# Attention in eight steps of four heads, with other work moved between engines in the first two stages

### What is the reference?

```python
x = x + tanh(g_xattn[0]) * L0_xattn(layernorm(x), ...)   # long convolution of v*x2, weighted by x1
x = x + tanh(g_ffn[0])   * L0_ffn(layernorm(x), ...)     # 8 experts, top 2, and a shared one
x = x + tanh(g_xattn[1]) * L1_xattn(layernorm(x), mask, ctx, ...)
x = x + tanh(g_ffn[1])   * L1_ffn(layernorm(x), ...)     # 64 experts, top 6, and a shared one

def L1_xattn(x, mask, adapter):            # 32 heads of 8 channels
    q, k, v = rope(x @ Wq), rope(x @ Wk), x @ Wv
    w = softmax(q @ k.T / sqrt(8) + mask)
    a = tanh(gate) * softmax(q @ (adapter @ Wk).T / sqrt(8))
    return (w @ v + a @ (adapter @ Wv)) @ Wo
```

### What does the change do?

Attention: a step now covers one group of four heads, tokens and adapter together. Its scores fill two banks, one exponential of 128x1024 reads both, and there is no second pair of score banks, so the scores of a step wait for the exponential of the step before. The products with the values follow one step later. The pairs for the maxima stand at steps 0, 1, 2, 3, 4, 4, 5, 5 of eight (before: 0, 2, 4, 5, 6, 7, 9, 10 of sixteen).

The first stages: four of the sixteen low parts (chunks 11 to 14) go to GpSimd after its kv products; a chunk's load waits for a high part only; GpSimd's product U stands before its eleventh kv product instead of behind the last; the memsets of attention's constants stand at the program's start and before the kv products instead of behind the first feed-forward layer's norms; the first transposes wait for the identity's load only; the first norm of the feed-forward layer stands between the mixer's residual additions.

```diff
-                    sp.wait_ge(chunk_lo, h + 1)
+                    if h > 1:
+                        sp.wait_ge(chunk_hi, h - 1)
                     sp.dma_start(w_raw[:, bass.ds(h * WCHUNK, WCHUNK)], w_ffn0[h]).then_inc(in_raw[par], 16)
...
+            attn.constants_gpsimd(pool, range(2, 7))
             pool.wait_ge(a_vt, 4)
...
+                    if h == 10:
+                        pool.wait_ge(a_skip, 1)
+                        pool.tensor_tensor(U..., CTXT..., SK..., ALU.mult).then_inc(a_u, 1)
                     pool.wait_ge(a_y, h + 1)
...
+            for n, h in enumerate(DOWN_CHUNKS):
+                split_lo(pool, h + 1, bass.ds(h * WCHUNK, WCHUNK), down_lo)
+                if n == 1:
+                    ffn0.norm.gpsimd(pool, FIRST)
...
         def mixer_tensor(pe):
...
-            pe.wait_ge(in_const, 16 * 6)
+            pe.wait_ge(in_ident, 16)
...
-                    split_lo(dve, h + 1, bass.ds(h * WCHUNK, WCHUNK), chunk_lo)
+                    if h not in DOWN_CHUNKS:
+                        split_lo(dve, h + 1, bass.ds(h * WCHUNK, WCHUNK), chunk_lo)
...
-            PAIR_STEPS = (0, 2, 4, 5, 6, 7, 9, 10)
+            PAIRS = ((0,), (1,), (2,), (3,), (4, 5), (6, 7), (), ())
...
+            def sk_tensor(self, pe, b, par, g):
...
+                if 8 * b + g > 0:
+                    pe.wait_ge(self.skread, 8 * b + g)
+                for n, m in enumerate((mask_hi, mask_lo)):
+                    pe.matmul(ps[:, 2, :].rearrange("p (t q) -> p t q", t=4), ident_r[:],
+                              m[:, par, :].unsqueeze(1).to_broadcast([P, 4, TOK]), start=(n == 0), stop=False)
+                for a in range(2):
+                    mm = pe.matmul(ps[:, 2 + a, :], KAT[:, par, g, a, :], QB[:, g, :, :].rearrange("p t q -> p (t q)"),
+                                   start=(a == 1), stop=True)
+                mm.then_inc(self.sk, 1)
...
+                    for g in range(QUADS):
+                        self.sk_tensor(pe, b, par, g)
+                        if g > 0:
+                            self.pv_tensor(pe, b, par, g - 1)
+                        elif out:
+                            self.pv_tensor(pe, b - 1, 1 - par, QUADS - 1)
+                        pairs = self.PAIRS[g] if maxima else ()
+                        for m in pairs[:1]:
+                            self.sq_tensor(pe, b + 1, 1 - par, m)
...
-                    for k in range(16):
-                        act.wait_ge(self.sk, 16 * b + k + 1)
-                        act.wait_ge(self.pv, 16 * b + k + 1)
-                        act.activation(PR[:, k % 4, :, :].rearrange("p t q -> p (t q)"), ps[:, 2 + k % 2, :],
-                                       ACT.Exp).then_inc(self.skread, 1)
+                    for g in range(QUADS):
+                        act.wait_ge(self.sk, 8 * b + g + 1)
+                        if 8 * b + g > 1:
+                            act.wait_ge(self.pv, 8 * b + g - 1)
+                        at = 2 * (g % 2)
+                        act.activation(PR[:, at:at + 2].rearrange("p a t q -> p (a t q)"),
+                                       ps[:, 2:4, :].rearrange("p a n -> p (a n)"), ACT.Exp).then_inc(self.skread, 1)
...
         def _(pool):
+            attn.constants_gpsimd(pool, range(2))
             mixer_gpsimd(pool)
             ffn0.gpsimd(pool, attn.weights_gpsimd)
-            attn.constants_gpsimd(pool)
```

More of the change, by code:

```diff
@@ L201, in program @@
         in_x = [sem("in_x0"), sem("in_x1")]
-        in_ctx, in_const, in_late = sem("in_ctx"), sem("in_const"), sem("in_late")
+        in_ctx, in_const, in_late, in_ident = sem("in_ctx"), sem("in_const"), sem("in_late"), sem("in_ident")
         in_toep = [sem("in_toep0"), sem("in_toep1")]
         in_raw = [sem("in_raw0"), sem("in_raw1")]
-        chunk_hi, chunk_lo, later_lo = sem("chunk_hi"), sem("chunk_lo"), sem("later_lo")
+        chunk_hi, chunk_lo, down_lo, later_lo = sem("chunk_hi"), sem("chunk_lo"), sem("down_lo"), sem("later_lo")
+        DOWN_CHUNKS = range(11, 15)
         consts = sem("consts")
@@ L231, in mixer_sync @@
             sp.dma_start(X[:, 4:8, :], x[4:8].rearrange("b s c -> s b c")).then_inc(in_x[1], 16)
-            sp.dma_start(ident[:], ident_d).then_inc(in_const, 16)
+            sp.dma_start(ident[:], ident_d).then_inc(in_ident, 16)
             sp.dma_start(CTXT[:], ctx_t.rearrange("p (k b s) -> p k b s", k=KC, b=NSEQ)).then_inc(in_ctx, 16)
@@ L250, in mixer_scalar @@
         def mixer_scalar(act):
-            act.wait_ge(in_const, 16 * 6)
+            act.wait_ge(in_const, 16 * 5)
             act.activation(TG[:], G[:], ACT.Tanh).then_inc(gates_ready, 1)
@@ L272, in mixer_gpsimd @@
                     h = 2 * i + par
+                    if h == 10:
+                        pool.wait_ge(a_skip, 1)
+                        pool.tensor_tensor(
+                            U[:].rearrange("p k b (h j) -> p (k b h) j", j=GI),
+                            CTXT[:].rearrange("p k b (h j) -> p (k b h) j", j=GI),
+                            SK[:].unsqueeze(2).to_broadcast([P, KC * NSEQ * GROUPS, GI]), ALU.mult).then_inc(a_u, 1)
                     pool.wait_ge(a_y, h + 1)
@@ L318, in mixer_vector @@
             st = Steps(dve, a_steps, 0)
-            dve.sem_inc(chunk_lo, 2)
             dve.memset(mhalf[:], -0.5).then_inc(consts, 1)
@@ L337, in mixer_vector @@
                                   ALU.subtract, ALU.mult).then_inc(a_xn, 1)
-            dve.wait_ge(in_const, 16 * 6)
+            dve.wait_ge(in_ident, 16)
+            dve.wait_ge(in_const, 16 * 5)
             dve.tensor_copy(ident_r[:], ident[:]).then_inc(consts, 1)
@@ L379, in mixer_vector @@
                 dve.scalar_tensor_tensor(xs, ps[:, n, :], TG[:, 0:1], xs, ALU.mult, ALU.add).then_inc(a_res, 1)
+                if n == 0:
+                    dve.wait_ge(a_res, 1)
+                    ffn0.norm.stats(dve, FIRST)
+                if n == 1:
+                    ffn0.norm.aggregate(dve, FIRST)
+                    ffn0.norm.variance(dve, FIRST)
+                if n == 2:
+                    ffn0.norm.scale(dve, FIRST)
         class Norm:
@@ L659, in d_tensor @@
                     pe.wait_ge(self.res, 1 + b)
+                    if self.layer == 0 and b is FIRST:
+                        pe.wait_ge(down_lo, len(DOWN_CHUNKS))
                 k0, nk = TGROUPS[g]
@@ L681, in tensor @@
                 if self.layer == 0:
-                    pe.wait_ge(chunk_lo, 2 + GROUPS)
+                    pe.wait_ge(chunk_lo, GROUPS - len(DOWN_CHUNKS))
                 else:
@@ L736, in vector @@
                 dve.wait_ge(consts, 6 if self.layer == 0 else 8)
-                self.norm.vector(dve, 0, lambda: None)
+                if self.layer == 1:
+                    self.norm.vector(dve, FIRST, lambda: None)
                 self.x_vector(dve, 0)
@@ L763, in gpsimd @@
             def gpsimd(self, pool, beside=None):
-                self.norm.gpsimd(pool, 0)
+                if self.layer == 1:
+                    self.norm.gpsimd(pool, FIRST)
                 if beside:
@@ L895, in query_blocks_sync @@
                 if b is not FIRST:
-                    sp.wait_ge(self.sk, 16 * (b - 1) + 8 * (part + 1))
+                    sp.wait_ge(self.sk, 8 * (b - 1) + 4 * (part + 1))
                 self.used_up(sp, self.half_front(b), self.FQT1)
@@ L947, in weights_gpsimd, with constants_gpsimd @@
                 pool.tensor_tensor(wa_lo[:], wa_raw[:], wa_hi[:].bitcast(F32), ALU.subtract).then_inc(later_lo, 1)
-            def constants_gpsimd(self, pool):
-                for tile, value in ((QS[:], 0.0), (AS[:], 0.0), (KS[:], 0.0), (QB[:].bitcast(F32), 0.0), (VOUT[:], 0.0),
-                                    (VINN[:], 0.0), (ONES[:], 0.0)):
-                    pool.memset(tile, value).then_inc(self.setup, 1)
[L954 to L958, removed]
+            def constants_gpsimd(self, pool, which):
+                tiles = ((QB[:].bitcast(F32), 0.0), (QS[:], 0.0), (AS[:], 0.0), (KS[:], 0.0), (VOUT[:], 0.0),
+                         (VINN[:], 0.0), (ONES[:], 0.0))
+                for n in which:
+                    tile, value = tiles[n]
+                    pool.memset(tile, value).then_inc(self.setup, 1)
+                if 6 in which:
+                    pool.wait_ge(self.setup, 4)
+                    pool.memset(KS[:, :, 24:27:2], 1.0).then_inc(self.setup, 1)
+                    pool.memset(AS[:, :, 25:28:2], 1.0).then_inc(self.setup, 1)
+                    pool.wait_ge(self.setup, 7)
+                    pool.memset(ONES[:, 24:32], 1.0).then_inc(self.setup, 1)
             def next_weights(self, b, slot):
@@ L1037, in max_tensor, with pv_tensor @@
                              ).then_inc(self.mxt, 1)
[L1039 to L1044, removed]
-                    pe.wait_ge(self.mask_lo, b + 1)
[L1046 to L1058, removed]
+            def sk_tensor(self, pe, b, par, g):
+                if g % 4 == 0:
```

(98 more changed lines are left out.)

5 lines of the change are left out of this document (removed).

### What did one profiled run look like?

One profiled execution on the slowest core, in us unless ns is written; L12 is line 12 of the kernel. 1 busy time (PEld: TensorE's weight loads), 2 busy tenths in 40 slices (PEclk: granted clock), 3 DMA queues, 4 the chain that ended last, 5 costly groups with the idle time before them and its releaser, 6 DMA issues.

```text
span 806.1 us, 14053 instructions
## 1 busy us (share of the span) xinstructions
PE 701.2 (87%) x5384; PEld 541.9 (67%) x5384; DVE 437.6 (54%) x1431; ACT 319.3 (40%) x663; POOL 179.3 (22%) x218
## 2 busy tenths in 40 slices
PE   2886799999969757889898998989886899999998
PEld 2332799999969535556565665656554688888887
DVE  5999555555575254654545354554542454454553
ACT  2122344444424314362626262626253244444442
POOL 3465200000040310230313131313011222222222
PEclk9999799999989865997969595969698699999999
DMA  5254100000000000111111111110110000000000
GB/s 169 88 166 126 52 2 1 1 1 1 1 1 1 14 10 20 53 42 32 42 32 42 31 42 31 29 45 20 47 35 22 1 8 7 7 7 8 7 1 14
DMA packets 20834, 25.37 MB, mean 31 GB/s; under 512 B 2720, under 2 KB 16416, under 8 KB 20512
## 3 DMA queue, kind: packets, MB, share of 16 engines
q1 hardware_dynamic: 20768, 24.47, 10.7%
HBM read 19.75 MB, written 1.05 MB: 26 GB/s over the span
## 4 chain that ended last, share of the span: by engine, by line
PE 70%; DVE 25%; DMA 1%; issue 1%; ACT 1%; SPq 1%; POOL 0%; DVEq 0%; ACTq 0%; PEldq 0%
PE ps L83 16%; PE ps L84 14%; PE ps L85 14%; PE ps L1066 7%; DVE ps L1325 4%; PE ps L1029 4%; PE ps L634 4%; PE ps L1050 4%; DVE row_max L1322 3%; DVE xn_then_rope L1346 3%; PE ps L1052 3%; PE ps L1010 2%; DVE w_lo L226 2%; DVE z L361 2%; DVE mixed_t L368 2%; DVE row_max L1325 1%
## 5 line engine op out<-in xcount | busy, mean ns | idle before, releaser
L83 PE MATMUL ps<-w_hi,xt_hi 128*128 128x352 f32 (+4 forms) x368 | 133.8, 364 | 9.0 <-DVE hidden L604 7.1
L1246 ACT ACTIVATE probs<-ps 128x512 f32<-128x512 f32 x128 | 76.9, 603 | 130.4 <-PE ps L1066 81.9
L84 PE MATMUL ps<-w_lo,xt_hi 128*128 128x352 f32 (+4 forms) x368 | 127.8, 347 | 0.0
L85 PE MATMUL ps<-w_hi,xt_lo 128*128 128x352 f32 (+4 forms) x368 | 127.8, 347 | 0.0
L1322 DVE TENSOR_REDUCE row_max<-ps 128x2 f32<-128x256 f32 x128 | 53.5, 418 | 124.4 <-PE ps L1029 124.4
L593 ACT ACTIVATE silu_gate<-ps 128x176 f32<-128x176 f32 (+1 forms) x168 | 56.9, 339 | 149.2 <-PE ps L85 148.9
L83 PEld LDWEIGHTS ps<-w_hi,xt_hi 128*128 128x128 f32 x368 | 71.5, 194 | 16.6 <-DVE hidden L604 7.4
L83 PE MATMUL ps<-w_hi,hidden_t_hi 128*128 128x256 f32 (+1 forms) x272 | 81.9, 301 | 0.0
L84 PE MATMUL ps<-w_lo,hidden_t_hi 128*128 128x256 f32 (+1 forms) x272 | 76.2, 280 | 0.0
L85 PE MATMUL ps<-w_hi,hidden_t_lo 128*128 128x256 f32 (+1 forms) x272 | 76.2, 280 | 0.0
L85 PEld LDWEIGHTS ps<-w_hi,xt_lo 128*128 128x128 f32 x368 | 71.4, 194 | 6.0
(11 more groups left out here) (170 smaller groups left out, 1389.8 us busy)
## 6 DMA issues: line engine op xcount, KB each, us to landing
w_raw<-in_w_ffn SPq DMA_DIRECT2D x32, 404.0 KB, 3.2
q_blocks<-q_t SPq DMA_DIRECT2D x64, 48.0 KB
toeplitz<-in_toep SPq DMA_DIRECT2D x16, 128.0 KB, 3.0
residual<-in_x SPq DMA_DIRECT2D x2, 512.0 KB, 4.5
ctx_t<-in_ctx_t SPq DMA_DIRECT2D x1, 1024.0 KB, 7.1
wa_raw<-in_w_attn SPq DMA_DIRECT2D x1, 1024.0 KB, 4.8
q_blocks<-max_t SPq DMA_DIRECT2D x64, 8.0 KB
out<-residual SPq DMA_DIRECT2D x8, 128.0 KB, 1.7
```

The source lines that it names most:

```text
L83: pe.matmul(out, hi, w_hi, start=first, stop=False)
L84: pe.matmul(out, hi, w_lo, start=False, stop=False)
L85: return pe.matmul(out, lo, w_hi, start=False, stop=last)
L1246: act.activation(PR[:, k % 4, :, :].rearrange("p t q -> p (t q)"), ps[:, 2 + k % 2, :], ACT.Exp).then_inc(self.skread, 1)
```

### What were the times without the change?

| what | value |
|---|---|
| median of three runs | 807.63 us |
| the profiled execution's own time | 807.88 us |
| its span | 806.1 us |
| TensorE matmul busy | 701.2 us, 87% |
| VectorE busy | 437.6 us, 54% |
| ScalarE busy | 319.3 us, 40% |
| GpSimd busy | 179.3 us, 22% |
| mean granted TensorE clock | 0.896 |
| chain that ended last | TensorE 70%, VectorE 25% |
| exponentials of 128x512 | 128 of 603 ns mean |
| the mixer's VectorE chain, one of 16 groups | 1.13 (times x1) + 0.91 (low part) + 1.13 (sum) us |
| TensorE's three convolution products of one group | 56.16 to 59.00 us |

### What happened to the run time?

The edit saved 3.9% of the run time.

The changed kernel takes 775.48 us (median of four runs, 771.03 to 776.86) against 805.76 us of the kernel before (median of four, measured beside it): a ratio of 0.961, with a 95% interval of 0.956 to 0.967.

What follows compares the result with a forecast made beforehand. TensorE was taken to bound attention and the feed-forward layers, VectorE the mixer and, once per attention pass, TensorE. The sum 807.6 - 8 (memsets) - 3 (mixer) - 24 (attention), about 773 us, was taken as 775 us, between 755 and 797.

Steps and rivals of the forecast that it cites:

- Attention: The attention passes: a net gain of 3.5 us per pass, 24 us over seven passes.
- half of TensorE's wait for the row maxima: Attention: half of the 3.26 us idle gap per pass goes, and with it part of the low clock.
- fewer changes between kinds of matmul: Attention: a kind's first matmul instruction takes 0.48 us; fewer changes gain about 1.5 us per pass.
- The extra waits: Attention: the single set of score banks adds short waits for the exponential, a loss of about 1 us per pass.
- the last pass gains nothing: Attention: the last pass, with nothing beside it, gains 0 us.
- The memsets: First feed-forward layer: moving GpSimd's memsets away brings back about 8 us, with the low-clock stretch behind the gap.
- their new place: Beside the mixer's first normalisation the memsets may hold VectorE about as much as the earlier transposes bring: 0.
- The mixer: The mixer stage: moved low parts, product U, earlier loads and the earlier norm together gain 3 us.
- GpSimd's product U at its earlier place: Mixer: U, now before the eleventh kv product, costs about 2 us.
- the earlier loads and the earlier norm: Mixer: earlier loads of weight chunks and the earlier feed-forward norm together gain about 3 us.
- The first term: Mixer: four low parts of 0.91 us leave VectorE, but only about 1.5 us come back, TensorE being close behind.

### Why was the prediction right, and where not?

**The main cause.** The eight attention passes gave 28.7 of the 32.7 us (312.7 to 284.1 us). Two things gave it: where TensorE's pairs of score products for the next sequence's row maxima stand in a pass, together with VectorE's order of work beside them, and the merged steps. With the new places in the old sixteen steps the whole kernel took 789.1 us, and the passes 297.1 us. With the merged steps but the pairs close together, in the steps that answer to their old places, it took 805.5 us, as before the change (805.8), and the passes 314.1 us.

The new places gave 15.6 us of TensorE's time with its idle time unchanged (40.3 and 40.4 us): the mean granted clock rose from 0.83 to 0.90. The longest wait within a pass was 2.1 us there for 3.26, and TensorE was at 1.2 GHz for 7 to 10 us from about there on, where it had been for 14 to 17. That the shorter wait is what shortened the stretch is a reading of these traces; no run changed a wait alone. On top of that the merged steps gave 13.1 us: 22.1 us less busy time at nearly the same clock, less 9.1 us more idle. The rows of one step put most of the 22.1 us on matmuls of one kind that now stand together (two score matmuls took 0.56 us side by side and 0.33 and 0.43 apart); no run grouped the matmuls without merging the steps. The joined exponential has no part in it that the runs can tell: with it made as two again the kernel took 775.9 us.

**Attention, 24 us forecast, 28.7 measured.** The forecast was that half of TensorE's wait for the row maxima, 3.26 us per pass, would go, and with it part of the low clock. The wait went to 1.75 us, and its total from 26.9 to 14.2 us, as forecast, but the total idle time rose from 40.3 to 49.5 us: waits for the maxima's split, 9.1 us, and for the adapter's keys, 7.8 us, came in its place. The profile names neither in the kernel before. So the forecast was right that the wait would halve and the clock rise; no idle time came back.

In its sizes it was part luck. Behind its 3.5 us per pass stand 3.0 for the wait and the clock, 21 us in seven passes, where the new places gave 15.6; and 1.5 per pass for fewer changes between kinds of matmul, 10.5 us in seven, where the merged steps took 22.1 us off TensorE's busy time. The extra waits were put at 1 us per pass, and 9.1/8 = 1.1 us is what idle grew by, but they were forecast as waits for the exponential, and the waits that the profile names are those for VectorE, with 0.7 us in all for the exponential. That the last pass gains nothing was wrong: it went from 34.1 to 31.4 us. It has the same merged steps, and eight times the 0.35 us that the rows of one step show are an estimate of 2.8 us.

**The memsets, 8 us forecast, 7.3 measured in the layer.** In the last sequence a VectorE normalisation of 0.41 us took 8.70 us beside GpSimd's ten memsets, and TensorE idled 7.15 us. With them moved away the layer shrank from 181.4 to 174.1 us; with them alone put back it took 184.0 us, so they cost up to 9.9 us. That their new place would cost about what the earlier transposes bring was right as well: VectorE reached the mixer's loop at 26.0 us (25.9 before), and at 23.3 us with the memsets put back. The Trainium skill says on its page "SBUF — State Buffer", section "SBUF: two separate sides", that VectorE and GpSimd share a pair of ports as an exclusive lock, and that the loser blocks fully. The traces agree that one waits for the other, but not on how long. In the layer the VectorE operation did not get in between two memsets and waited for all of them, 8.7 us, in two kernels. At the program's start it did get in: there four operations of this kind took 0.97 to 1.35 us, each of them ending 0.15 us behind one memset. What makes the difference no run shows.

**The mixer, 3 us gained forecast, 4.2 us lost (2 to 4 by the scatter of its end).** This is the step that failed. The mixer is the first stage; VectorE, which bounds it, forms in each of its groups the low part of a chunk of weights (the rest that rounding leaves). The forecast counted 1.5 us for four low parts moved to GpSimd, 2 us lost by GpSimd's product U at its earlier place, and 3 us gained by the earlier loads and the earlier norm (2.5 in sum, taken as 3). Nothing in it priced what happens when VectorE's low part and a GpSimd product run at the same time. The first term was undersized: a group without its low part took 2.4 us for 3.2, which gives 3.1 us for four, and one of them had met U before, which gives 1.3 more. The other twelve of the sixteen groups took 8.7 us more than before, and that is the loss. VectorE's low part reads two tensors from SBUF, and when it meets a GpSimd product it waits for its end and then takes its 0.9 us. The timelines of the two engines in the kernel after, VectorE first:

```profile
43.27 2.50 DVE L227 TENSOR_TENSOR w_lo<-w_raw,w_hi 128x808 fp32r<-128x808 f32 x1
```

```profile
42.96 1.95 POOL L287 TENSOR_TENSOR kv<-v_t,ctx_t 128x1024 f32<-128x1024 f32 x1 [2.73 <-PE ps L316]
```

The product ended at 44.91 us, the low part 0.86 us later. The rule of the same page of the Trainium skill (two SBUF inputs against a GpSimd operation that reads SBUF) agrees. Before the change the two met in the first groups and, but for U, not after them; GpSimd's products then stood beside VectorE's sums and its operations on PSUM, which kept their 1.13 us. With the load's wait alone put back the mixer ended at 91.7 us for 92.3, which is within its scatter, and with U put back as well at 86.8 us: together the two moves cost 5.5 us in the traces, where the forecast had U at 2 us and the loads as a gain. By the timed runs the kernel with both put back (773.8 us) can't be told from the changed kernel. The split between the two stays open, since U was not put back alone. The earlier norm gained next to nothing: its last operation took 1.97 us beside GpSimd's low parts, and the stretch from the last sum to the first transposes of the layer was 7.3 us long, 7.5 before.

**The total.** 775 us was forecast and 775.5 measured. That it is so close is luck: attention's 5 us more and the mixer's 7 us less almost cancel, and the forecast of 775 was itself the sum's 772.6 rounded up.

### What carries over to other kernels?

A wait in a dense stretch costs more than its length when the clock falls with it, so look at how a pass's idle time is divided and not only at its total; here other places for the same work, at equal idle time, gave 15.6 us. In this kernel merged steps paid only with the waits around them apart, and what they saved was TensorE's time between kinds of matmul, not the joined exponential. Before work is moved to GpSimd, or a transfer is let start earlier, look at what VectorE reads at that moment: two engines that just missed each other can come to meet in every second turn.

### What did the runs show of the hardware?

- Beside ten memsets in a row on GpSimd, 8.7 us from 222.50 to 231.2, a VectorE operation of 0.41 us took 8.70 us: it got no turn between them. Beside the memsets at the start of the kernel after, the same kind of operation got a turn after each one and took 0.97 to 1.35 us.
- A VectorE operation with two inputs in SBUF (a low part, 0.9 us alone) took 2.50 us when it started 0.3 us behind a GpSimd product of 1.95 us, and 4.36 us beside one of 3.75 us.
- One exponential of 128x1024 across two PSUM banks took 1.02 us, two of 128x512 0.60 us each, and with these overlapping the kernel was as fast (775.9 and 775.5 us).
- In the kernel before the clock fell from 1.00 to 0.50 in or just behind an idle stretch of 3.26 us, in six passes, and stayed there for 14 to 17 us. With the new places alone it fell to 0.50 in or just behind a wait of 2.1 us, for 7 to 10 us. In the kernel after it was 0.62 in the 3 us from 397, behind waits of 1.75 and 0.54 us, and back at 1.00 in the next; around waits of 1.51 and 1.30 us in the same pass it was low for some 7 us.
